# A twelve-stage decoder on eight cores: softmax normalization moved ahead of the transposes, factor softmaxes of q and k joined, residuals added by matmul, first loads on two queues

## The chip, the cores and the metric

The kernel runs on all 8 cores of one Trainium2 chip. Each core works on 4 of 32 batch entries and nothing passes between cores. A time is device microseconds of the slowest core. A core has a tensor engine (PE, its weight loads are PEld), a vector engine (DVE), a scalar engine (ACT), a GpSimd engine (POOL) and a sync engine (SP). Each engine works through its own list of instructions in order; semaphores join them.

## The reference, cut to what matters

x is (32, 128, 128): 32 sequences of 128 tokens of width 128; the context has 77 tokens of width 128. Four layers of three blocks each follow each other. Each block's result is added to x and the sum is normalized (mean and variance over the 128 features):

```python
x = _layernorm(x + _L0_attn_ref(x, ...))     # 12 such lines: attention, cross attention, feed-forward, for layers 0 to 3
```

Four kinds of block matter here.

- The first attention (stage `l0a`) and the kernelized attention (`l2a`), worked on in groups of two entries.
- The wide attentions: `l1a` (16 heads of 64, a window of 32 tokens) and `l1x` (16 heads of 64, over the 77 context tokens). Both are softmax(q k) v, then an output projection.
- The factor transformer (`l3x`): 8 heads of 16. In `_mhla`, A = softmax(K / 2)ᵀ V and B = softmax(Q / 2) A; both softmaxes run over the 16 features of a head, and in the first of two such attentions a mask is added to Q. It has three normalizations of its own, each of a residual sum.
- Others are computed beside these in the same way before and after the change.

## The kernel before, in words

Every stage is a set of generators, one for each engine and each lane or batch entry. At each `yield` a generator gives up its engine; the lists in `ORDER` say, for each engine, which stage's generator takes the next step (`l1a0*2` is two steps of lane 0 of `l1a`). So the order of the work is written out by hand. An instruction that waits holds up all that stands behind it on its engine, other lanes' work included. Stages overlap where the lists let them. Two lanes (even and odd entries) have four PSUM banks each; in `l3x` all four entries run at once, each on two banks.

**Start.** `sync_program` issues all first loads on SP (L2428) in the order that `first_loads` gives: identity, x, the three weights of `l0a`, `cols`, `rows` (7 bias rows of 128 on 96 partitions, 336 KB), `const` (279 KB), the context, mask, wide rows, the weights of `l0x`, then the large weights of `l1a` and the ternary matrices. `first_steps` on DVE waits for `cols`, `rows` and x, and splits the first bias row into three bf16 parts (`split_rows`, L2467 to L2477). PE needs that part for its bias matmul (L2400), and only then may ACT read q, k and v. The `constants` program, one step of DVE's list and its first, converts two constants and splits the other six rows; it stands before the first step of `l0a`.

**Wide attentions** (`wide_head_attention`). For each entry PE projects q, k and v (L1126, L1136, L1146) and makes the scores in `CHUNKS`, four of four heads in `l1a` and three of 6, 6 and 4 heads in `l1x`. DVE takes the maximum of each (L1412), ACT the exponentials into `e` (L1317), PE transposes them (`weigh`, L1183), ACT copies the transposes to `w` (L1324), and PE multiplies by v (L1193) into the banks `PV`. The weights are not normalized at this point. Instead `normalize_turned` sums `e` over the keys (L1420) and inverts the sum (L1422); POOL spreads the reciprocals over 64 columns a head (L1100, written over `qT`); PE transposes these (L1205) into the banks `RT`; ACT copies them to `oT` (L1335, `turned_sums`); and DVE multiplies the product by them (L1428). PE makes the output projection (L1238) from `oT`.

**Factor stage** (`FactorHeads`, `factor_transformer`). q and k lie in buffers of their own. On DVE `dve_low` takes the maximum over each head's 16 features of k, adds the mask to q in the first attention, takes q's maximum, and subtracts both (L2045 to L2056). ACT makes two exponentials (L2029, L2031). `dve_normalize`, called once for k and once for q, sums, inverts and multiplies (L2066, L2068, L2070). PE makes A (L2000), turns q (L2004), makes B (L2011), and after a block transpose on DVE (L2080) the output projection (L2018). `add` on DVE adds the residual (L2213) ahead of the statistics; `scale` writes the normalized y (L1666, L1672). A last addition makes y + x (L2248).

**Grouped stages.** `Residual.dve_stats` (L321) adds x to the result of `l0a` and `l2a` on DVE ahead of the statistics; `dve_write` writes the new x (L334).

## Time and profile before

| | |
|---|---|
| three runs | 491.19, 504.92, 521.94 us, median 504.92 |
| the profiled execution | 488.27 us |
| span of its slowest core | 486.5 us |
| spans of the cores | 478.5 to 486.5 us |
| instructions on that core | 8464 |
| PE, DVE, ACT, POOL busy | 402.5, 331.6, 230.5, 132.9 us |

The span runs from the first to the last instruction of the slowest core; 1.8 us of the execution's own time lie around it. Busy times overlap between engines. On this core `l0a` runs until about 30 us, `l1a` from about 103 to 170, `l1x` to about 228, `l3a` to about 417, `l3x` from about 409 to 467, and the last stage to the end. A matmul's length contains its way through the array, so many matmuls in a row overlap: the time that a row gives for a merged group (x8) is that from the first start to the last end.

### The profile page before, as it was taken

How to read it: one execution, taken by the hardware profiler on the slowest of the kernel's cores; microseconds unless marked ns; L12 is line 12 of the kernel's file. 1: busy time of each engine (PE TensorE's matmuls, PEld its weight loads, DVE VectorE, ACT ScalarE, POOL GpSimd, SP SyncE). 2: the span in 40 equal slices, each digit the busy share in tenths (PEclk: the TensorE clock that was granted, in tenths of full speed). 3: DMA queues.
4: the chain of work that ended last, by engine and by line, in shares of the span. 5: the costliest groups of instructions: out<-in, count | busy, mean ns of one | idle time of the engine just before them, and what ended most of it. 6: DMA issues, size and time to landing. Idle time of an engine off the chain costs nothing.

```text
span 486.5 us, 8464 instructions; the slowest of 8 cores (478.5 to 486.5 us)
## 1 busy us (share of the span) xinstructions
PE 402.5 (83%) x2920; PEld 317.6 (65%) x2920; DVE 331.6 (68%) x962; ACT 230.5 (47%) x666; POOL 132.9 (27%) x235
## 2 busy tenths in 40 slices
PE   3469789989999899998477697899999998687645
PEld 2236468867887787876256455689888988565313
DVE  2989847755656645479985668475657466899686
ACT  1328755368758467586232379842212213224232
POOL 4234120120335315434572433200000020112333
PEclk9669955999999999999755989999999999989655
DMA  7704000012000020000150060130021000000000
GB/s 171 255 8 92 1 0 2 1 58 118 2 1 0 2 82 1 1 1 2 40 212 1 0 260 2 44 131 1 0 67 36 1 1 1 1 0 1 1 0 22
DMA packets 10128, 19.75 MB, mean 41 GB/s; under 512 B 2502, under 2 KB 6534, under 8 KB 9574
## 3 DMA queue, kind: packets, MB, share of 16 engines
q1 hardware_dynamic: 10086, 19.22, 12.5%
q8 instruction: 23, 0.38, 0.3%
q14 instruction: 19, 0.16, 0.1%
HBM read 18.95 MB, written 0.26 MB: 40 GB/s over the span
## 4 chain that ended last, share of the span: by engine, by line
PE 61%; DVE 18%; ACT 12%; issue 5%; SPq 1%; DMA 1%; DVEq 1%; POOL 1%; POOLq 0%; ACTq 0%
PE bank L861 5%; PE bank L1136 4%; PE bank L1146 4%; PE bank L1126 4%; PE bank L1238 4%; PE bank L849 4%; PE bank L850 4%; PE bank L1167 3%; PE bank L597 3%; PE bank L1218 3%; PE bank L610 2%; ACT l1a_e L1317 2%; PE bank L1156 2%; ACT l0x_e L700 1%; SPq L2428 1%
## 5 line engine op out<-in xcount | busy, mean ns | idle before, releaser
L943 DVE TENSOR_TENSOR l2f_h<-l2f_sg,bank 128x256 f32<-128x256 f32 x32 | 12.9, 417 | 17.8 <-ACT l2f_sg L894 17.7
L894 ACT ACTIVATE l2f_sg<-bank 128x256 f32<-128x256 f32 x32 | 11.4, 383 | 23.6 <-PE bank L850 23.5
L849 PE MATMUL bank<-l2f_xT,l2f_w_l2f_w 128*128 128x256 f32 x64 | 19.4, 384 | 0.1
L861 PEld LDWEIGHTS bank<-l2f_w_l2f_w,l2f_h 128*128 128x128 f32 x128 | 17.6, 191 | 2.5 <-issue 0.9
L1317 ACT ACTIVATE l1a_e<-bank,l1a_top 128x128 f32<-128x128 f32 x64 | 17.6, 404 | 3.2 <-DVE l1a_top L1412 3.2
L850 PE MATMUL bank<-l2f_xT,l2f_w_l2f_w 128*128 128x256 f32 x64 | 19.0, 379 | 0.0
L861 PE MATMUL bank<-l2f_w_l2f_w,l2f_h 128*128 128x128 f32 x128 | 18.5, 277 | 0.4 <-DVE l2f_h L943 0.4
L1414 DVE TENSOR_TENSOR l3a_w<-bank,w_const 128x512 f32<-128x512 f32 x16 | 10.0, 684 | 11.4 <-PE bank L1167 11.4
L700 ACT ACTIVATE l2x_e<-l2x_e,l2x_top 128x77 f32<-128x77 f32 x64 | 16.9, 355 | 0.9 <-DVE l2x_top L737 0.8
L1317 ACT ACTIVATE l1x_e<-bank,l1x_top 128x77 f32<-128x77 f32 x64 | 14.6, 372 | 5.1 <-DVE l1x_top L1412 5.1
L527 POOL TENSOR_TENSOR l0x_kspread<-l0x_kT,w_const 128x1232 f32<-128x1232 f32 x4 | 9.2, 2297 | 25.4 <-ACT l0x_kT L679 25.4
L1677 POOL TENSOR_SCALAR l3a_n_ve<-l3a_n_mv 128x1 f32<-128x1 f32 x4 | 0.9, 224 | 53.0 <-DVE l3a_n_mv L1660 53.0
L1412 DVE TENSOR_REDUCE l1a_top<-bank 128x4 f32<-128x512 f32 x16 | 10.2, 680 | 7.0 <-PE bank L1172 6.9
L1218 PE MATMUL bank<-l3a_v,l3a_w 128*128 128x65 f32 x128 | 14.9, 275 | 0.1
L1218 PEld LDWEIGHTS bank<-l3a_v,l3a_w 128*128 128x128 f32 x128 | 14.6, 192 | 0.3 <-issue 0.3
L700 ACT ACTIVATE l0x_e<-bank,l0x_top 128x77 f32<-128x77 f32 x64 | 14.3, 355 | 0.8 <-DVE l0x_top L737 0.8
L1309 ACT ACTIVATE l3a_v<-bank 128x512 f32<-128x512 f32 x8 | 4.7, 598 | 20.4 <-PE bank L1146 20.4
L527 POOL TENSOR_TENSOR l2x_kspread<-l2x_kT,w_const 128x1232 f32<-128x1232 f32 x4 | 9.0, 2260 | 15.8 <-ACT l2x_kT L679 15.8
L850 PEld LDWEIGHTS bank<-l2f_xT,l2f_w_l2f_w 128*128 128x128 f32 x64 | 12.2, 190 | 1.6
L1677 POOL TENSOR_SCALAR l2f_res_ve<-l2f_res_mv 128x2 f32<-128x2 f32 x2 | 0.5, 232 | 44.0 <-DVE l2f_res_mv L1660 44.0
L597 PE MATMUL bank<-l0x_kspread,l0x_q 128*128 128x462 f32 (+1 forms) x24 | 11.7, 573 | 0.4 <-DVE l0x_q L755 0.3
L1428 DVE TENSOR_TENSOR l1a_oT<-bank,l1a_oT 128x512 f32<-128x512 f32 x8 | 5.5, 689 | 9.3 <-ACT l1a_oT L1335 8.7
(526 smaller groups left out, 1271.5 us busy)
## 6 DMA issues: line engine op xcount, KB each, us to landing
l2x_fb<-in_fside SPq DMA_DIRECT2D x4, 616.0 KB, 7.4
l2f_w_l2f_w<-in_l2f_w SPq DMA_DIRECT2D x1, 2048.0 KB, 8.5
w_l1a_qkv<-in_l1a_qkv SPq DMA_DIRECT2D x1, 1536.0 KB, 9.7
l1x_w_l1x_wkv<-in_l1x_wkv SPq DMA_DIRECT2D x1, 1024.0 KB, 6.3
l2f_w_l2f_w<-in_l2f_w SPq DMA_DIRECT2D x1, 1024.0 KB, 10.5
l1f_w_l1f_wide<-in_l1f_wide SPq DMA_DIRECT2D x1, 960.0 KB, 4.6
w_l1a_out<-in_l1a_out SPq DMA_DIRECT2D x1, 512.0 KB, 11.1
w_l1f_w<-in_l1f_w SPq DMA_DIRECT2D x2, 256.0 KB, 10.9
```

What stands on the lines that cost most here:

```text
L527: pool.tensor_tensor(kspread[:, p], kT[:, p, :].unsqueeze(1).to_broadcast([P, HEADS, S2]), core.mask_h8.unsqueeze(2).to_broadcast([P, HEAD ...
L597: last = pe.matmul(out, q[:, p, :], kspread[:, p, h0:h1, :], start=True, stop=not masked)
L700: last = act.activation(e[:, p, h, :], src, ACT.Exp, bias=top[:, p, h:h + 1])
L849: pe.matmul(pg(c, p)[0:m, :], wg, res.xT[:, p, :], start=True, stop=True)
L850: pe.matmul(pu(c, p)[0:m, :], wu, res.xT[:, p, :], start=True, stop=True).then_inc(hidden_done[p], 1)
L861: last = pe.matmul(ybank(y, p)[:, b * D:(b + 1) * D], h[:, p, c % buffers, b * T:(b + 1) * T], w, start=(k == 0 and b == 0), stop=(k == le ...
L1126: last = pe.matmul(bank[p][Q[half]][:, (c % 4) * T:(c % 4 + 1) * T], wq[:, c * 128:(c + 1) * 128], xT[:, p, :], start=True, stop=True)
L1136: last = pe.matmul(bank[p][KB[half]][:, (c % 4) * K:(c % 4 + 1) * K], wk[:, c * 128:(c + 1) * 128], src, start=True, stop=True)
L1146: pe.matmul(bank[p][V[half]][0:K, :], src, wv[:, half * 512:(half + 1) * 512], start=True, stop=True).then_inc(v_done, 1)
L1218: last = pe.matmul(bank[p][OB[c]][:, (h - h0) * (HD + 1):(h - h0 + 1) * (HD + 1)], w[:, p, place[h], :], v[:, p, h, :], start=True, stop=True)
L1238: last = pe.matmul(bank[p][Y][:, 0:D], (oT[:, p] if soft else oT)[:, c, :], wo[:, c, :], start=(c == 0), stop=(c == 7 and not bias_row))
L1317: last = act.activation(e[:, p, h, :], scores_in(p, c)[:, h - h0, :], ACT.Exp, bias=top[:, p, h:h + 1])
```

## The change

- **Wide softmaxes.** `normalize_weights` sums, inverts and multiplies each chunk of `e` in place on DVE. `weigh` transposes a chunk once it is normalized. The reciprocals' spread on POOL, their transposes on PE, and DVE's products with the turned reciprocals are gone. `values` on ACT copies the product of weights and v to `oT`.
- **Factor softmaxes.** q and k lie beside each other in one buffer, and in PSUM too (`pair`); one maximum, one subtraction, one exponential, one sum, one reciprocal and one product serve both. In the first attention the mask is added on PE, by a bf16 matmul with the identity.
- **Residuals on PE.** In `l0a`, `l2a` and `l3x` x or y is added by a matmul with the identity into the same PSUM sum; statistics and normalization read PSUM. In `l3x` POOL makes x + b3 ahead of time, and the last `scale` adds it.
- **First loads.** Seven of the loads are issued by ACT before its other work: `cols`, the first bias row, the context, `const`, the other six rows, mask and wide rows. The others stay on SP. The other rows count in the same group as `const`, so who waits for `const` waits for both. The split of the other rows is six steps instead of one, four of them ahead of the first step of `l0a`.
- **Order.** The lists of all four engines are written anew.

```diff
@@ -315,11 +317,12 @@
-    def dve_stats(self, dve, p, y, ready, value):
+    def pe_add(self, pe, p, ps, stop):
+        return pe.matmul(ps[:, 0:GT], self.core.ident, self.x(p).rearrange("p g d -> p (g d)"), start=False, stop=stop)
...
+    def dve_stats(self, dve, p, total, ready, value):
...
-        self.st.x_ready(dve, p * G + G - 1)
-        dve.tensor_tensor(self.r[:, p], y, self.x(p), ALU.add).then_inc(self.sum_ready, 1)
-        self.dve_moments(dve, p)
+        self.norm.dve_moments(dve, p, p + 1, total)
@@ -328,10 +331,10 @@
-    def dve_write(self, dve, p):
+    def dve_write(self, dve, p, total):
...
-            dve.tensor_scalar(self.core.x[:, p * G + b, :], self.r[:, p, b, :], self.norm.mv[:, p, b, 0:1],
+            dve.tensor_scalar(self.core.x[:, p * G + b, :], total[:, b, :], self.norm.mv[:, p, b, 0:1],
@@ -397,8 +400,8 @@
-            last = pe.matmul(pv[p][:, at], aT16[:, p, at], v16[:, p, at], start=True, stop=True)
-        last.then_inc(y_done, 1)
+            pe.matmul(pv[p][:, at], aT16[:, p, at], v16[:, p, at], start=(b == 0), stop=False)
+        res.pe_add(pe, p, pv[p], True).then_inc(y_done, 1)
@@ -1091,16 +1092,6 @@
-            if soft:
-                yield
...
-                pool.wait_ge(inverted, count(t))
-                for k in range(2):
-                    pairs, of = whole[:, p, 4 * k:4 * k + 4, :], rinv[:, p, 8 * k:8 * k + 8]
-                    last = pool.tensor_copy(pairs.rearrange("p f (a d) -> p (f a) d" if cross else "p f (a d) -> p a f d", a=2),
-                                            of.unsqueeze(2).to_broadcast([P, 8, HD]) if cross else
-                                            of.rearrange("p (a f) -> p a f", a=2).unsqueeze(3).to_broadcast([P, 2, 4, HD]))
-                last.then_inc(spread, 1)
@@ -1176,7 +1167,8 @@
-                pe.wait_ge(exped, count(t, NC, max(chunk_of(4 * c + 3), EB[c])))
+                pe.wait_ge(e_ready, count(t, NC, chunk_of(4 * c + 3)))
+                pe.wait_ge(exped, count(t, NC, EB[c]))
@@ -1193,19 +1185,6 @@
-                if half == 0:
-                    yield
-                    pe.wait_ge(spread, count(t))
-                    for k in range(2):
-                        if k and RT[k] == RT[0]:
-                            pe.wait_ge(rT_ready, count(t, 2, 0))
-                        else:
-                            pe.wait_ge(w_ready, count(t, 4, EB.index(RT[k])))
-                        for at in range(4):
-                            last = pe.transpose(bank[p][RT[k]][:, at * T:(at + 1) * T], whole[:, p, 4 * k + at, :], core.ident)
-                        last.then_inc(r_turned, 1)
-                        if k == 0:
-                            yield
@@ -1325,15 +1301,15 @@
-        def turned_sums(t):
+        def values(t):
...
-                act.wait_ge(r_turned, count(t, 2, half))
-                act.activation(oT[:, p, 4 * half:4 * half + 4, :].rearrange("p c t -> p (c t)"), bank[p][RT[half]][:, :],
-                               ACT.Copy).then_inc(rT_ready, 1)
+                act.wait_ge(o_done, count(t, 2, half))
+                act.activation(oT[:, p, 4 * half:4 * half + 4, :].rearrange("p c t -> p (c t)"), bank[p][PV[half]][:, :],
+                               ACT.Copy).then_inc(oT_ready, 1)
@@ -1415,17 +1391,18 @@
-        def normalize_turned(t):
-            dve.wait_ge(exped, count(t, NC, NC - 1))
-            dve.tensor_reduce(sums[:, p, :], e[:, p], AX.X, ALU.add).then_inc(summed, 1)
-            dve.wait_ge(summed, count(t))
-            dve.reciprocal(rinv[:, p, :], sums[:, p, :]).then_inc(inverted, 1)
-            for half in range(2):
-                yield
-                dve.wait_ge(rT_ready, count(t, 2, half))
-                dve.wait_ge(o_done, count(t, 2, half))
-                heads = oT[:, p, 4 * half:4 * half + 4, :].rearrange("p c t -> p (c t)")
-                dve.tensor_tensor(heads, bank[p][PV[half]][:, :], heads, ALU.mult).then_inc(oT_ready, 1)
+        def normalize_weights(t):
+            for c, (h0, h1) in enumerate(CHUNKS):
+                if c:
+                    yield
+                dve.wait_ge(exped, count(t, NC, c))
+                dve.tensor_reduce(sums[:, p, h0:h1], e[:, p, h0:h1, :], AX.X, ALU.add).then_inc(summed, 1)
+                dve.wait_ge(summed, count(t, NC, c))
+                dve.reciprocal(rinv[:, p, h0:h1], sums[:, p, h0:h1]).then_inc(inverted, 1)
+                yield
+                dve.wait_ge(inverted, count(t, NC, c))
+                dve.tensor_tensor(e[:, p, h0:h1, :], e[:, p, h0:h1, :],
+                                  rinv[:, p, h0:h1].unsqueeze(2).to_broadcast([P, h1 - h0, K]), ALU.mult).then_inc(e_ready, 1)
@@ -1990,18 +1967,21 @@
-            last = pe.matmul(self.area(t, k)[0:rows, :], rhs, w[:, :], start=True, stop=True)
+            add_mask = self.masked and k == 1
+            last = pe.matmul(self.area(t, k)[0:rows, :], rhs, w[:, :], start=True, stop=not add_mask)
+            if add_mask:
+                pe.matmul(self.by_head(self.area(t, k)), self.core.identb[:, :],
+                          self.core.diagb[:, :].unsqueeze(1).to_broadcast([P, self.H, self.E]), start=False, stop=True)
...
-        pe.wait_ge(self.k_ready, n)
+        pe.wait_ge(self.ready, n)
...
-        pe.matmul(self.area(t, 2), self.k[0:self.K, t, :], self.v[0:self.K, t, :], start=True, stop=True).then_inc(self.a_done, 1)
+        pe.matmul(self.area(t, 2), self.qk[0:self.K, t, 1, :], self.v[0:self.K, t, :], start=True, stop=True).then_inc(self.a_done, 1)
...
-        pe.wait_ge(self.q_ready, t + 1)
-        pe.transpose(self.area(t, 0), self.q[:, t, :], self.core.ident).then_inc(self.q_turned, 1)
+        pe.transpose(self.area(t, 0), self.qk[:, t, 0, :], self.core.ident).then_inc(self.q_turned, 1)
@@ -2012,11 +1992,11 @@
-    def pe_output(self, pe, t):
+    def pe_output(self, pe, t, before):
...
+        pe.matmul(self.area(t, 0), self.core.ident, before, start=True, stop=False)
...
-            last = pe.matmul(self.area(t, 0), self.rows[:, t, u, 0, :], self.wo[:, u, :],
-                             start=(u == 0), stop=(u == 1))
+            last = pe.matmul(self.area(t, 0), self.rows[:, t, u, 0, :], self.wo[:, u, :], start=False, stop=(u == 1))
...
-        act.wait_ge(self.k_low, n)
-        act.activation(self.k[0:self.K, t, :], self.k[0:self.K, t, :], ACT.Exp, scale=0.5).then_inc(self.k_exp, 1)
-        act.wait_ge(self.q_low, n)
-        act.activation(self.q[:, t, :], self.q[:, t, :], ACT.Exp, scale=0.5).then_inc(self.q_exp, 1)
+        act.wait_ge(self.low, n)
+        act.activation(self.qk[:, t].rearrange("p k d -> p (k d)"), self.qk[:, t].rearrange("p k d -> p (k d)"), ACT.Exp,
+                       scale=0.5).then_inc(self.exped, 1)
...
-        n, K = t + 1, self.K
+        n = t + 1
...
-        k_src, q_src = self.area(t, 2)[0:K, :], self.area(t, 1)
-        dve.tensor_reduce(self.top[0:K, t, 1, :], self.by_head(k_src), AX.X, ALU.max).then_inc(self.k_top, 1)
-        if self.masked:
-            dve.tensor_tensor(self.by_head(self.q[:, t, :]), self.by_head(q_src),
-                              self.core.diag_mask.unsqueeze(1).to_broadcast([P, self.H, self.E]), ALU.add).then_inc(self.q_masked, 1)
-            dve.wait_ge(self.q_masked, n)
-            q_src = self.q[:, t, :]
-        dve.tensor_reduce(self.top[:, t, 0, :], self.by_head(q_src), AX.X, ALU.max).then_inc(self.q_top, 1)
-        dve.wait_ge(self.k_top, n)
-        dve.tensor_tensor(self.by_head(self.k[0:K, t, :]), self.by_head(k_src),
-                          self.top[0:K, t, 1, :].unsqueeze(2).to_broadcast([K, self.H, self.E]), ALU.subtract).then_inc(self.k_low, 1)
-        dve.wait_ge(self.q_top, n)
-        dve.tensor_tensor(self.by_head(self.q[:, t, :]), self.by_head(q_src),
-                          self.top[:, t, 0, :].unsqueeze(2).to_broadcast([P, self.H, self.E]), ALU.subtract).then_inc(self.q_low, 1)
...
-    def dve_normalize(self, dve, t, j):
...
-        n, rows = t + 1, self.K if j else P
-        at, exped, summed, inverted, ready = ((self.q, self.q_exp, self.q_sum, self.q_inv, self.q_ready),
-                                              (self.k, self.k_exp, self.k_sum, self.k_inv, self.k_ready))[j]
-        tot, of = self.tot[0:rows, t, j, :], self.by_head(at[0:rows, t, :])
-        dve.wait_ge(exped, n)
-        dve.tensor_reduce(tot, of, AX.X, ALU.add).then_inc(summed, 1)
-        dve.wait_ge(summed, n)
-        dve.reciprocal(tot, tot).then_inc(inverted, 1)
-        dve.wait_ge(inverted, n)
-        dve.tensor_tensor(of, of, tot.unsqueeze(2).to_broadcast([rows, self.H, self.E]), ALU.mult).then_inc(ready, 1)
+        top, src = self.top[:, t, :], self.by_head(self.pair(t))
+        dve.tensor_reduce(top, src, AX.X, ALU.max).then_inc(self.top_ready, 1)
+        dve.wait_ge(self.top_ready, n)
+        dve.tensor_tensor(self.both(t), src, top.unsqueeze(2).to_broadcast([P, 2 * self.H, self.E]), ALU.subtract).then_inc(self.low, 1)
...
+    def both(self, t):
+        return self.by_head(self.qk[:, t].rearrange("p k d -> p (k d)"))
...
+    def dve_normalize(self, dve, t):
+        n, tot = t + 1, self.tot[:, t, :]
+        dve.wait_ge(self.exped, n)
+        dve.tensor_reduce(tot, self.both(t), AX.X, ALU.add).then_inc(self.summed, 1)
+        dve.wait_ge(self.summed, n)
+        dve.reciprocal(tot, tot).then_inc(self.inverted, 1)
+        dve.wait_ge(self.inverted, n)
+        dve.tensor_tensor(self.both(t), self.both(t), tot.unsqueeze(2).to_broadcast([P, 2 * self.H, self.E]), ALU.mult).then_inc(self.ready, 1)
@@ -2126,6 +2100,10 @@
+        core.wait_load(pool, "l3x")
+        st.x_ready(pool, t)
...
+        pool.tensor_tensor(xb[:, t], core.x[:, t:t + 1, :], w["b3x"].unsqueeze(1), ALU.add).then_inc(xb_ready, 1)
...
-        pe.matmul(area(t, 0), zT[:, t, :], w["l3x_d2"][:, :], start=True, stop=True).then_inc(f_done, 1)
+        pe.matmul(area(t, 0), core.ident, y[:, t, 0, :], start=True, stop=False)
+        pe.matmul(area(t, 0), zT[:, t, :], w["l3x_d2"][:, :], start=False, stop=True).then_inc(f_done, 1)
...
-        def add(k, before, ready):
+        def moments(k, ready):
...
-            dve.tensor_tensor(s[:, t], area(t, 0).unsqueeze(1), before, ALU.add).then_inc(y_summed[k], 1)
-            dve.wait_ge(y_summed[k], n)
-            norms[k].dve_moments(dve, t, n, s[:, t])
+            norms[k].dve_moments(dve, t, n, area(t, 0).unsqueeze(1))
...
-            norms[k].dve_centre(dve, t, n, s[:, t], s[:, t], w[f"g{k + 1}"]).then_inc(y_centred[k], 1)
+            norms[k].dve_centre(dve, t, n, s[:, t], area(t, 0).unsqueeze(1), w[f"g{k + 1}"]).then_inc(y_centred[k], 1)
...
+            if k == 2:
+                dve.wait_ge(xb_ready, n)
+                norms[k].dve_scale(dve, t, n, r[:, t], s[:, t], xb[:, t, 0, :]).then_inc(sum_ready, 1)
+                return
...
-            add(k, y[:, t] if k else x_t, m.y_done)
+            moments(k, m.y_done)
...
-        add(2, y[:, t], f_done)
+        moments(2, f_done)
...
-        dve.wait_ge(y_ready[2], n)
-        dve.tensor_tensor(r[:, t], y[:, t], x_t, ALU.add).then_inc(sum_ready, 1)
...
-    core.rows = core.load_first("rows", [PARTS, len(ROWS), D], "first")
+    core.rows = core.sb("w_rows", [PARTS, len(ROWS), D])
+    core.load(core.rows[:, 0:1, :], d["rows"][:, 0:1, :], "first", core.first_loads)
...
-    early = core.first_loads[:2] + core.stages[0].loads + core.first_loads[2:]
-    core.load(core.cT[:, :, 0:S2], core.dram["cT"], "ctx", early)
-    late = []
...
+    x, beside, late = core.first_loads[:2], core.first_loads[2:4], []
+    core.load(core.cT[:, :, 0:S2], core.dram["cT"], "ctx", beside)
+    beside += core.first_loads[4:]
+    core.load(core.rows[:, 1:, :], core.dram["rows"][:, 1:, :], "const", beside)
...
-            core.load(core.w[name][:], core.dram[name], group, early)
+            core.load(core.w[name][:], core.dram[name], group, beside)
...
-    return early + core.stages[1].loads + late
+    return x + core.stages[0].loads + core.stages[1].loads + late, beside
...
+        if k + 1 < PARTS // 32:
+            yield
...
-        split_rows(core, dve, slice(1, len(ROWS)), 5, core.filled)
+        dve.tensor_copy(core.diagb[:, :], core.diag_mask)
+        yield
+        yield from split_rows(core, dve, slice(1, len(ROWS)), 5, core.filled)
@@ -2601,6 +2588,8 @@
+            for tile, dram, group in beside:
+                act.dma_start(tile, dram).then_inc(core.loaded[group][0], 16)
...
```

The first words of the new lists:

```diff
@@ ORDER @@
...
-        l0a0*2 l0x0 l0a1 l0x1 l0a1 l0a0 l0a1 l0a0*3 l0x0 l0a1 l0x0 l0a1*2 l0x0 l0x1 l0x0 l0x1 l0x0*2 l0x1*2
+        l0a0*2 l0a1 l0x0 l0a1 l0a0 l0a1 l0a0*2 l0a1 l0x1 l0a0 l0a1 l0x0 l0x1 l0x0*3 l0x1 l0x0*3 l0x1*4 l0x0*4
...
-        constants l0a0 l0a1 l0x1 l0a0*2 l0a1 l0a0*3 l0a1 l0a0 ternary l0a1 l0a0 ternary l0a1 l0a0*2 l0a1*2
+        constants*4 l0a0 l0a1 l0a0*2 l0a1 l0a0 l0a1 l0x0 l0a0 l0a1 l0a0*2 ternary l0a1*2 constants l0a1 l0a0
...
```

## Rows read from the trace of the kernel before

**Rows 1.** The page, busy us (share of the span) and instructions of an engine.

```profile
PE 402.5 (83%) x2920; PEld 317.6 (65%) x2920; DVE 331.6 (68%) x962; ACT 230.5 (47%) x666; POOL 132.9 (27%) x235
```

**Rows 2.** Stretches: from:to, length, busy us (x instructions), granted clock, DMA share, GB/s.

```profile
14.00:30.00 16.00, 6.18 (x26) 3.77 (x25) 13.81 (x35) 4.23 (x13) 5.58 (x4) 0.61 0.50 165
105.00:170.00 65.00, 62.13 (x574) 50.33 (x573) 37.05 (x68) 45.17 (x137) 20.80 (x30) 1.00 0.09 34
170.00:226.00 56.00, 52.11 (x439) 43.84 (x439) 33.10 (x73) 40.99 (x120) 22.43 (x37) 1.00 0.06 19
420.00:442.00 22.00, 16.04 (x87) 12.59 (x87) 20.59 (x86) 5.82 (x25) 3.94 (x10) 0.92 0.00 1
442.00:461.00 19.00, 14.07 (x60) 9.01 (x60) 14.48 (x56) 6.41 (x22) 6.55 (x16) 0.80 0.00 0
```

**Rows 3.** Timeline, 0 to 18 us: start, length, instruction, count, [idle before, releaser].

```profile
3.99 0.42 SPq L2428 DMA_DIRECT2D w_const<-in_const  x1
...
6.29 1.19 PE L375 MATMUL bank<-l0a_xT,l0a_w_l_wq 128*128 128x256 f32 x2 [0.56 <-ACT l0a_xT L316]
...
9.60 0.23 DVE L2460 CAST ident<-w_ident 128x128 f16<-128x128 f32 x1 [7.70 <-DMA w_rows<-in_rows]
...
11.68 0.28 PE L2400 MATMUL bank<-bias_parts,pick 96*128 96x256 bf16 x1 [2.48 <-DVE bias_parts L2477]
...
13.33 0.47 ACT L415 ACTIVATE l0a_q<-bank,w_cols 128x256 f32<-128x256 f32 x1
...
15.61 0.95 DVE L2472 TENSOR_TENSOR w_rows<-w_rows,bias_parts 32x768 f32<-32x768 f32 x1
...
17.17 0.29 DVE L433 TENSOR_SCALAR l0a_q<-l0a_q 128x256 f16<-128x256 f32 x1
```

**Rows 4.** DMA issues before 60 us: size, us from issue to landing.

```profile
w_rows<-in_rows SPq DMA_DIRECT2D x1, 336.0 KB, 6.1
...
w_const<-in_const SPq DMA_DIRECT2D x1, 279.0 KB, 6.2
```

**Rows 5.** Groups by line, 100 to 172 us: busy, mean ns, idle before.

```profile
L1412 DVE TENSOR_REDUCE l1a_top<-bank 128x4 f32<-128x512 f32 x16 | 10.2, 680 | 7.0 <-PE bank L1172 6.9
...
L1428 DVE TENSOR_TENSOR l1a_oT<-bank,l1a_oT 128x512 f32<-128x512 f32 x8 | 5.5, 689 | 9.3 <-ACT l1a_oT L1335 8.7 <-PE bank L1193 0.4 <-issue 0.2
```

**Rows 6.** Timeline, 118 to 142 us.

```profile
123.64 1.22 DVE L1412 TENSOR_REDUCE l1a_top<-bank 128x4 f32<-128x512 f32 x2
...
129.74 2.25 DVE L1420 TENSOR_REDUCE l1a_sums<-l1a_e 128x16 f32<-128x2048 f32 x1
...
133.56 1.09 PE L1205 MATMUL bank<-w_ident,l1a_qT 128*128 128x128 f32 x8
```

**Rows 7.** Timeline of DVE, 428 to 438 us.

```profile
427.75 0.28 DVE L2045 TENSOR_REDUCE l3x_top<-bank 96x8 f32<-96x128 f32 x1
...
428.55 0.27 DVE L2066 TENSOR_REDUCE l3x_tot<-l3x_q 128x8 f32<-128x128 f32 x1
...
429.09 0.29 DVE L2070 TENSOR_TENSOR l3x_q<-l3x_q,l3x_tot 128x128 f32<-128x128 f32 x1
...
429.30 0.28 DVE L2066 TENSOR_REDUCE l3x_tot<-l3x_k 96x8 f32<-96x128 f32 x1
...
432.46 0.28 DVE L2213 TENSOR_TENSOR l3x_s<-bank,w_x 128x128 f32<-128x128 f32 x1
...
432.77 0.29 DVE L1656 BATCH_NORM_STATS2 l3x_n_bn<-l3x_s 128x6 f32<-128x128 f32 x1
...
433.93 0.77 DVE L2080 STREAM_TRANSPOSE l3x_rows<-bank 128x256 f32<-128x256 f32 x2
...
434.63 0.30 DVE L1666 SCALAR_TENSOR_TENSOR l3x_s<-l3x_s,l3x_n_mv,l3x_w_l3x_wide 128x128 f32<-128x128 f32 x1
```

**Rows 8.** Timeline, 450 to 474 us.

```profile
460.26 0.80 PE L2176 MATMUL bank<-l3x_w_l3x_d,l3x_zT 96*128 96x128 f32 x2 [0.36 <-ACT l3x_zT L2204]
```

**Rows 9.** The residual addition at L321: min/median/max ns, first to last start.

```profile
L321 DVE TENSOR_TENSOR l0a_r<-bank,w_x x2: 415/420/425, 23.7 to 30.1; 128x256 f32<-128x256 f32 x2
```

177 lines of the change are left out of this document (90 added, 87 removed).

## The prediction

> **What bounds the kernel now.** I read the page first, for the busy shares: PE has the most work, DVE is second, and no engine is full [rows 1]. So the stages were read one by one in the table of stretches [rows 2]. Three kinds of stretch touch the change. At the start (14 to 30 us) DVE is the full engine, 13.81 of 16 us, while PE works 6.18 at a granted clock of 0.61. In the two wide softmax attentions (105 to 170 and 170 to 226 us) PE works 62.13 of 65 and 52.11 of 56 us at a granted clock of 1.00 (2.4 GHz); DVE has 37.05 and 33.10 us of work there. In the factor stage DVE is full first (20.59 of 22 us), and in its last 19 us no engine is.
>
> The timeline of the start shows why DVE is the gate [rows 3]. It is idle until 9.60 us, when `w_rows` lands; that load was issued eighth on the one queue and took 6.1 us [rows 4]. The split of the first bias row lasts until PE's bias matmul at 11.68; PE had then waited for it 2.48 us, since 9.20. ACT has the first q at 13.33 us, but DVE is still splitting the other bias rows and takes up that q only at 17.17.
>
> **The change, part by part.** The sum is made against the profiled execution, 488.27 us (span 486.5). The median of the three runs shown, 504.92, lies 16.65 us above it, and the fastest of them, 491.19, lies 2.9 above.
>
> *Start.* The two queues issue at the same time, and only 48 KB of rows (a seventh of 336) gate the first split. `cols` and that slice should land with x, at about 5 us, and the split of 2.0 us (9.60 to 11.65) ends by about 7.1; PE then makes the bias matmul at 9.2 instead of 11.68, and ACT can have q some 2.5 us earlier. What gates DVE next is `const` and the other rows, then four steps, which now stand first in DVE's list. The last subtraction, which began at 15.61 us, and the copy behind it move to later; what stays took from 11.65 to 15.61, and a small cast is added: 4.2 us. `const` took 6.2 us from its issue at 4.0, so it landed by 10.2 [rows 3, 4]. I let the new group of two land at 10, so the first q is taken up at 14.2 instead of 17.2: **3 us**. Bounds: 0 if the group lands 3 us later, 5 if it lands with the first q. What is late next is the chain of l0a itself. ACT's list gets seven issues of some 0.42 us ahead of its first work, 3 us; x lands only at about 5 us, so they cost nothing, and 1 us if the table load comes behind x.
> The rows show the 16 DMA engines 0.50 busy still between 14 and 30 us [rows 2]. The Trainium skill (Trainium Kernel Development and Optimization, Key Constraints) says that loads issued from SP, ACT and POOL run on the same 16 engines, and that several issuers save only issue time; by that alone the start would give only the issue time, and const is issued only 1.5 to 2 us sooner. That is the second rival's first half.
>
> *Wide softmaxes.* Eight transposes of the reciprocals go from each of eight items (four in each attention). Eight of them take PE 1.09 us [rows 6]: −8.7 us on the engine that has 114.2 of 121 us full. POOL's spread goes too (129.74 to 133.56 us is the way from the sum over it to the transposes) [rows 6]; it was in the shadow of the other lane, so it counts nothing. The ACT copies stay in number and size. DVE loses a 2.25 us sum and two products of 0.69 per item, and gains for each of four quarters a sum, a reciprocal and a product. For 128x512 the nearest row is the maximum, 0.68 us, or 1.22 for two in a row, so 0.54 from start to start [rows 5, 6]. A reciprocal with its waits is some 0.25 us: the 0.75 us of a normalization in the factor stage less its sum of 0.28 and the 0.20 from its product to the next start [rows 7]. A quarter costs 0.68 + 0.25 + 0.54 = 1.5 us, an item 6.0 against 2.25 + 0.25 + 1.38 = 3.9. DVE gains 2.1 us an item in the first attention, 8 us over 65; less in the second, whose rows are 77 wide: I take 1.2, 5 us over 56. Then DVE is at 45 of 65 and 38 of 56 us, still below PE.
> What is new on the path: a quarter's transposes wait for its product, 1.5 us after its exponentials, instead of for the exponentials. PE's list is in order, so if PE stands there, the other lane's projections stand behind it. For most quarters PE has the other lane's work. The gain at the end is that the last copy no longer waits for sum, spread, transposes and a copy. PE's idle time is 6.8 us in the two stretches; I add 1.7 us to it, half of one quarter's wait for each of the two lanes in each stage (4 x 0.43). Sum **7 us**; bounds −4 (a quarter's wait of 1.5 bare in each of eight items, 12, against 8.7) and 10.
>
> *Factor stage.* In the full stretch DVE instructions follow each other by their start times [rows 7]. Four low steps of the second attention take 427.75 to 428.55, 0.80 us; a normalization takes 428.55 to 429.30, 0.75. An instruction over 128x256 is given by the block transposes: two in 0.70 from start to start, 0.35, and about 0.42 long when the next depends on it. So the joined low steps take 0.42 + 0.03 + 0.35 = 0.80: nothing in the second attention, 0.2 in the first, where the mask's addition goes to PE. The joined normalization holds two instructions of 0.35 in place of 0.20 each, so 0.75 + 0.30 = 1.05 instead of 1.50: 0.45, twice an item. Each residual addition goes: 432.46 to 432.77, 0.31, three an item, and the last one too. That is 0.2 + 0.90 + 0.93 + 0.3 = 2.3 us an item, 9.3 of the stage. About 60% lies in the stretch where DVE is full (all eight normalizations, at least six of the additions): 6 us. In the last 19 us the path goes PE, ACT, PE [rows 8], so what DVE saves counts little, and each addition removed (0.31) is replaced by a matmul with the identity in front of the last product: 0.2 to 0.4 at the low clock. I count that as equal. PE gets four small matmuls an item, some 16 x 0.15 = 2.4 us, beside 16.04 of 22 us of its own in the full stretch. POOL's new sum of x and bias is off the path; POOL has 3.94 of 22 us. Sum **6 us**; bounds 1 (a chain of latency, not of DVE's work) and 9.3.
>
> *Residuals of l0a and l2a.* An addition of 0.42 us goes from DVE four times; a 128x256 matmul of 0.6 (two in 1.19) comes on PE just in front of the statistics [rows 3, 9]. Both lie in one chain: +0.1 to −0.1 each, **0**. Bounds −1 and +1. The lists of all engines are written anew; no row prices that, so it is a part of the range only.
>
> **Sum.** 3 + 7 + 6 = 16 us: 488.3 − 16 = 472.3 for an execution like the profiled one; a plain run stood 2.9 above it at best, which gives **475**.
>
> **The rivals.**
> *Slower: PE stands at the new wait.* PE's list reaches a quarter's transposes while DVE still has sum, reciprocal and product before it. It decides from the point at which PE stands for 1.09 us an item; then the gain of the attentions is gone. Where all quarters but the first are bare, that is 3 x 1.5 x 4 + 2 x 1.5 x 4 = 30 us, less 8.7 and less the 9 of start and factor stage: +12, so 488.3 + 12 + 2.9 = 503. For it: ACT, with 45.17 of 65 us of work, and DVE would work by turns in one lane. Against it: two lanes, and DVE and ACT each under 75% of the stretch. Chance 0.07 (0.05 beyond 2%).
> *Weak: no gain at the start, and a factor stage of latency.* Both queues share engines, const lands at 13 us, 0; the factor stage gives 1 to 2; the attentions give 6: 8 us, 488.3 − 8 + 2.9 = 483. For it: the DMA share of 0.50, and the last 19 us, in which no engine is full. Chance 0.25.
> *More: all three at their good bounds,* 5 + 10 + 9 = 24 us: 467. For it: the low clock between 442 and 461 us (0.80), at the start (0.61), which a denser list of PE would shorten. The Trainium skill (TensorE: Matmul & The Clock Gate, Part 1) has the clock at half rate by default and released by activity; the two levels 1.2 and 2.4 GHz agree with 0.61 being a mixture. Chance 0.08.
>
> **How the numbers follow.** Forecast 0.60, weak 0.25, more 0.08, slower 0.07. 2% of the time is about 10 us, about what a measurement tells from no change. Faster by more: the forecast, the good case, and a little of the weak one, 0.69. Within 2%: the rest of the weak case and 0.02 of the slower, 0.26. Slower by more: 0.05. The range reaches from the good case, with one us to spare, 466, to the weak case and beyond it to no gain (488.3 + 2.9), 491. It leaves out most of the slower rival and a share of the low end.
>
> **What would show it.** Start: the first split ends near 7 us and the first q16 begins near 14. Attentions: no transposes of reciprocals, PE idle in them still under 10 us in all, DVE near 83 us; PE waiting for the products of `e` by more than a few us would speak for the slower rival. Factor stage: DVE's work falls by some 10 us, and the stretch from the first factor projection to the last statistics by 6; if DVE's work falls and the stretch stays, it was latency. The prediction is wrong if the idle time of PE grows by more than the 8.7 us that it loses in work, or if the start moves by less than 1 us.

## The result, and the profile after

Every time, range and ratio below leaves out the runs in which the cores of one die were slower than the others at a lower granted clock, or the whole run was over 1.5% above the fastest of its kernel, such as the 504.92 and 521.94 us of the kernel before.

The changed kernel takes 471.72 us (median of 4 runs, 471.09 to 472.82). In the same session the kernel before took 488.18 and 491.19. The ratio is 0.9635, with a 95% interval of 0.9575 to 0.9696. The forecast was 475 with a range of 466 to 491.

The first session's runs of the kernel before are slower than most of its later ones. Its medians in the three later sessions are 485.95 (6 runs, 482.84 to 488.49), 485.42 (2 runs) and 484.49 (9 runs, 483.64 to 490.30). Against these the gain is 13 to 14 us, and that is the better estimate of what the change is worth: two variants below that run as fast as the changed kernel have ratios of 0.973 and 0.974 within their own session, 13 us. The profiled executions give 488.27 and 471.09, 17.2 us. The changed kernel was timed in the first session only, so the experiments below are set beside its 471.72 us by absolute time, and each ratio is against the kernel before in the same session. A difference of 1 or 2 us in such a time says little alone. The lengths of stages say more: from the first query projection of l1a to that of l1x, all eight cores take 62.0 or 62.1 us in the changed kernel, and 61.9 to 62.1 in the eight variants, timed in two later sessions, that leave l1a and the loads alone.

The page of the changed kernel, busy us by engine and the two load queues (q10 is ScalarE's, new):

```profile
PE 393.4 (84%) x2889; PEld 314.7 (67%) x2892; DVE 334.7 (71%) x951; ACT 230.5 (49%) x658; POOL 126.7 (27%) x223
...
q1 hardware_dynamic: 9008, 18.23, 11.7%
q10 hardware_dynamic: 1190, 0.99, 0.8%
```

PE lost 9.1 us of work, POOL 6.2, and DVE gained 3.1 [rows 1]. The two profiled cores that those pages show (core 5 before, core 6 after) both have a long stretch of low granted clock between about 60 and 85 us, of unequal length, and core 6 after has another behind 200 us. So where stages are compared I take core 3 of the kernel before (span 478.9) and core 1 of the changed one (462.9), which lack them. The difference of their spans is 16.0 us.

These are the clean cores, and the time is that of the slowest. Before, the eight spans are 478.5 to 480.2 us on five cores and 482.6, 482.7 and 486.5 on three. After, four are 462.9 to 463.7 and four are 468.0 to 469.1. The slower four reach l1a 1.7 to 4.1 us later than core 1, and lose 2.3 to 3.9 us more in l1x, where their granted clock falls. So less than the 16.0 us of the clean cores reaches the time of the whole kernel.

First or last starts of the same instruction in both, us:

| event | before | after | difference | since the line above |
|---|---|---|---|---|
| DVE takes up the first q of l0a | 17.3 | 14.3 | −3.0 | −3.0 |
| first scores of l0x | 30.3 | 27.7 | −2.6 | +0.4 |
| first gates of l0f | 68.2 | 68.3 | +0.1 | +2.7 |
| first query projection of l1a | 97.6 | 94.6 | −3.0 | −3.1 |
| first query projection of l1x | 163.5 | 156.6 | −6.9 | −3.9 |
| last output projection of l1x | 227.5 | 215.5 | −12.0 | −5.1 |
| last scores of l2x | 290.8 | 276.1 | −14.7 | −2.7 |
| first gates of l2f | 304.4 | 294.3 | −10.1 | **+4.6** |
| first query projection of l3a | 347.7 | 339.0 | −8.7 | +1.4 |
| first factor projection (l3x) | 403.6 | 395.2 | −8.4 | +0.3 |
| end | 478.9 | 462.9 | −16.0 | −7.6 |

The two wide attentions and the factor stage each gave something, and between the last scores of l2x and l3a 6.0 us were lost again. The start's 3.0 us are gone by the first gates of l0f, and as much comes back before l1a. The code between those lines is the same in both kernels, so this is the new lists or the clock, and it was not taken apart. The stretches of the two wide attentions and the two halves of the factor stage follow: from:to, length, busy us (x instructions) of PE, PEld, DVE, ACT and POOL, granted clock, DMA share, GB/s. The kernel before, core 3:

```profile
97.60:163.50 65.90, 63.01 (x580) 51.21 (x580) 37.97 (x72) 45.35 (x137) 21.12 (x31) 1.00 0.12 33
163.50:227.50 64.00, 59.35 (x504) 50.09 (x505) 40.44 (x90) 42.74 (x124) 24.46 (x40) 1.00 0.06 17
403.60:440.00 36.40, 27.17 (x157) 21.46 (x157) 32.82 (x137) 13.19 (x46) 5.52 (x14) 0.95 0.00 1
440.00:478.90 38.90, 20.82 (x90) 11.46 (x90) 30.09 (x107) 10.58 (x27) 13.77 (x36) 0.68 0.03 8
```

The changed kernel, core 1:

```profile
94.60:156.60 62.00, 58.98 (x551) 47.68 (x550) 48.02 (x107) 45.43 (x137) 20.04 (x29) 1.00 0.10 36
156.60:215.50 58.90, 54.27 (x475) 47.10 (x474) 43.50 (x108) 42.77 (x124) 18.37 (x29) 1.00 0.06 18
395.20:428.00 32.80, 27.05 (x176) 21.69 (x176) 28.04 (x90) 13.27 (x39) 6.08 (x15) 1.00 0.00 1
428.00:462.90 34.90, 20.64 (x101) 12.47 (x99) 26.54 (x93) 10.17 (x25) 14.01 (x37) 0.76 0.03 8
```

Read length less PE's work: 2.89 and 4.65 us of idle before, 3.02 and 4.63 after. PE's idle time did not change, and the attentions became shorter by just the work that PE lost, 4.03 and 5.08 us. DVE's work rose by 10.1 and 3.1 us and almost nothing waited for it. On the slower four cores of the changed kernel l1a is as long, 62.0, but l1x takes 61.2 to 62.8 us, against 64.0 or 64.1 on all eight cores before. Core 6:

```profile
160.70:221.90 61.20, 57.01 (x475) 49.67 (x475) 43.93 (x110) 43.00 (x124) 18.37 (x29) 0.94 0.06 17
```

The same 475 matmuls take 57.01 us there, at a granted clock of 0.94, instead of 54.27 at 1.00. The waits of PE in the wide attentions (core 6; the columns are the total, the number of times, and the longest):

```profile
PE bank L1185 <- ACT l1x_w L1300: 2.7, 2, 2.4
...
PE bank L1175 <- DVE l1a_e L1404: 0.5, 1, 0.5
```

L1175 is the transposes of the weights, L1404 the new product. The new wait costs 0.5 us in all.

### The profile page after: what moved, and what is told of

Read it like the earlier page. It is cut to its first block, busy times and chain, and to the rows that moved or that the text cites. A ratio compares the mean times of both kernels' runs of the same rounds, so it can differ in the third digit from the quotient of the medians.

```text
span 469.1 us, 8372 instructions; the slowest of 8 cores (462.9 to 469.1 us)
## 1 busy us (share of the span) xinstructions
PE 393.4 (84%) x2889; PEld 314.7 (67%) x2892; DVE 334.7 (71%) x951; ACT 230.5 (49%) x658; POOL 126.7 (27%) x223
## 4 chain that ended last, share of the span: by engine, by line
PE 68%; ACT 12%; DVE 12%; issue 4%; DMA 2%; SPq 1%; POOL 0%; POOLq 0%; DVEq 0%; PEldq 0%; ACTq 0%; PEld 0%
PE bank L864 5%; PE bank L1117 5%; PE bank L1127 5%; PE bank L1214 5%; PE bank L1137 5%; PE bank L852 4%; PE bank L853 4%; PE bank L1158 4%; PE bank L1197 3%; PE bank L613 3%; ACT l0x_e L703 2%; PE bank L1185 2%; PE bank L1175 2%; ACT l2x_e L703 2%; PE bank L630 2%
## 5 line engine op out<-in xcount | busy, mean ns | idle before, releaser
L897 ACT ACTIVATE l2f_sg<-bank 128x256 f32<-128x256 f32 x32 | 11.6, 384 | 27.0 <-PE bank L853 26.8
L852 PE MATMUL bank<-l2f_xT,l2f_w_l2f_w 128*128 128x256 f32 x64 | 20.4, 403 | 0.2
L853 PE MATMUL bank<-l2f_xT,l2f_w_l2f_w 128*128 128x256 f32 x64 | 20.0, 395 | 0.0
L1293 ACT ACTIVATE l1a_e<-bank,l1a_top 128x128 f32<-128x128 f32 x64 | 18.4, 418 | 2.4 <-DVE l1a_top L1388 2.4
L864 PEld LDWEIGHTS bank<-l2f_w_l2f_w,l2f_h 128*128 128x128 f32 x128 | 18.4, 196 | 1.3
L1293 ACT ACTIVATE l1x_e<-bank,l1x_top 128x77 f32<-128x77 f32 x64 | 14.9, 372 | 4.8 <-DVE l1x_top L1388 4.8
L703 ACT ACTIVATE l0x_e<-bank,l0x_top 128x77 f32<-128x77 f32 x64 | 14.7, 364 | 3.8 <-DVE l0x_top L740 3.6
L1300 ACT ACTIVATE l1a_w<-bank 128x512 f32<-128x512 f32 x16 | 9.3, 639 | 9.1 <-PE bank L1175 9.1
L613 PE MATMUL bank<-w_ident,l2x_e 128*77 128x128 f32 x64 | 10.4, 313 | 3.5 <-ACT l2x_e L703 3.4
L613 PE MATMUL bank<-w_ident,l0x_e 128*77 128x128 f32 x64 | 10.0, 313 | 3.6 <-ACT l0x_e L703 3.6
L1654 POOL TENSOR_SCALAR l1x_n_ve<-l1x_n_mv 128x1 f32<-128x1 f32 x8 | 1.9, 235 | 40.1 <-DVE l1x_n_mv L1637 40.1
L613 PEld LDWEIGHTS bank<-w_ident,l2x_e 128*77 128x77 f32 x64 | 8.5, 172 | 5.6 <-ACT l2x_e L703 4.3
## 6 DMA issues: line engine op xcount, KB each, us to landing
w_l1a_qkv<-in_l1a_qkv SPq DMA_DIRECT2D x1, 1536.0 KB, 10.1
```

The lines of the kernel that those rows point to most:

```text
L613: last = pe.transpose(bank[p][c][0:S2, j * T:(j + 1) * T], e[:, p, 4 * j + c, :], core.ident)
L703: last = act.activation(e[:, p, h, :], src, ACT.Exp, bias=top[:, p, h:h + 1])
L852: pe.matmul(pg(c, p)[0:m, :], wg, res.xT[:, p, :], start=True, stop=True)
L853: pe.matmul(pu(c, p)[0:m, :], wu, res.xT[:, p, :], start=True, stop=True).then_inc(hidden_done[p], 1)
L864: last = pe.matmul(ybank(y, p)[:, b * D:(b + 1) * D], h[:, p, c % buffers, b * T:(b + 1) * T], w, start=(k == 0 and b == 0), stop=(k == le ...
L1293: last = act.activation(e[:, p, h, :], scores_in(p, c)[:, h - h0, :], ACT.Exp, bias=top[:, p, h:h + 1])
```

## The experiments

Each is the changed kernel with one thing edited. The letters of the theories are those of each expectation: A is mostly the prediction's working.

**One queue.** All first loads issued by SyncE, with the split of the rows kept.

```
-    return x + core.stages[0].loads + core.stages[1].loads + late, beside
+    return x + core.stages[0].loads + beside + core.stages[1].loads + late, []
```

> The changed kernel, but SP issues all first loads, in about the order of before (x, the weights of l0a, cols, the first bias row, context, const, the other rows, mask, wide rows, the weights of l0x); the split in six steps and all lists stay. Theory A (the two queues start the l0a chain 3 us sooner and that reaches the end): 2 to 4 us slower than the changed kernel's 471.7, so 474 to 476. Theory B (the few us of the start are absorbed in l0x and l0f, where the trace shows the first gates of l0f at 68.3 us in both kernels): 471 to 473.

Measured: 474.22 us (471.71 to 475.12, 4 runs), ratio 0.9744 (0.9661 to 0.9828), +2.5 us. Timeline of its start (core 0):

```profile
6.51 1.19 PE L378 MATMUL bank<-l0a_xT,l0a_w_l_wq 128*128 128x256 f32 x2 [0.56 <-ACT l0a_xT L318]
...
9.21 0.42 PE L2378 MATMUL bank<-bias_parts,pick 96*128 96x256 bf16 x1
...
13.65 0.68 PE L587 MATMUL bank<-w_cT,l0x_w_l0x_wk 128*128 128x77 f32 x2 [3.60 <-DMA l0x_w_l0x_wp<-in_l0x_wp]
...
14.87 0.29 DVE L436 TENSOR_SCALAR l0a_q<-l0a_q 128x256 f16<-128x256 f32 x1
```

and that of the changed kernel (core 6), with both queues:

```profile
7.65 0.22 DVE L2460 CAST bias_parts<-w_rows 32x128 bf16<-32x128 f32 x1
...
9.97 1.22 PE L378 MATMUL bank<-l0a_xT,l0a_w_l_wq 128*128 128x256 f32 x2 [3.58 <-DMA l0a_w_l_wv<-in_l_wv]
...
10.71 0.23 DVE L2472 CAST identb<-w_ident 128x128 bf16<-128x128 f32 x1 [2.85 <-DMA w_rows<-in_rows]
...
12.69 0.42 PE L2378 MATMUL bank<-bias_parts,pick 96*128 96x256 bf16 x1
...
14.74 0.29 DVE L436 TENSOR_SCALAR l0a_q<-l0a_q 128x256 f16<-128x256 f32 x1
```

What follows: with two queues the weights of l0a land later (PE begins at 9.97, not 6.51), so PE makes the bias matmul at 12.69 where one queue has it at 9.21; both are ready by the time DVE is through its casts. On core 0, the best of the eight, one queue with the **split of the rows** has the first q at 14.87 us, as early as two queues have it. Further down the second queue counts: with one, PE stands 3.60 us for l0x's weights. Over all eight cores, first starts:

| event, us | before | one queue | changed kernel |
|---|---|---|---|
| first q of l0a taken up | 15.3 to 17.3 | 14.9 to 16.9 | 14.3 to 15.4 |
| second q of l0a taken up | 17.4 to 18.4 | 17.7 to 19.7 | 15.5 to 16.9 |
| first scores of l0x | 29.8 to 30.9 | 30.0 to 32.0 | 27.7 to 29.1 |

So the split without the second queue wins little at the first q and nothing at the second or at the scores of l0x. The second queue without the split was not run.

**Put the transposes back on PE**, eight an item in both attentions, with nobody waiting for them.

```
                 last.then_inc(o_done, 1)
+                spare = ((1, 1) if cross else (1, 3))[half]
+                pe.wait_ge(w_ready, count(t, 4, EB.index(spare)))
+                for at in range(4):
+                    pe.transpose(bank[p][spare][:, at * T:(at + 1) * T], whole[:, p, 4 * half + at, :], core.ident)
```

> The changed kernel with eight transposes more on PE in every item of the two wide attentions, into banks that are free there, nobody waits for them: the PE work of the removed transposes, put back without their chain. Theory A (PE's work is what bounds these stages): 8 x 1.09 = 8.7 us slower, 480. Theory B (the shorter chain from sum to product gave the gain, PE has slack now): 0 to 3 us slower, 472 to 475.

Measured: 481.19 us (477.02 to 482.13, 8 runs), ratio 0.9891 (0.9846 to 0.9936), +9.5 us. The two stages on core 2, where the granted clock stays at 1.00:

```profile
95.90:159.80 63.90, 62.61 (x582) 50.83 (x581) 47.82 (x107) 45.80 (x137) 20.99 (x29) 1.00 0.11 34
159.80:222.60 62.80, 58.68 (x507) 50.36 (x507) 44.16 (x110) 42.91 (x124) 18.41 (x31) 1.00 0.05 17
```

PE has 8.0 us more of work there than in the changed kernel, and the stages are 1.9 and 3.9 us longer, 5.8 together; the rest filled PE's idle time. On the other seven cores l1a is as long and l1x takes 64.4 to 67.3 us, at a lower clock. So PE's work is what these stages follow, shown from the other side, but that the end moved by 9.5 for a forecast of 8.7 is in part the clock.

**No normalization.** The sums, reciprocals and products of the wide attentions are left out, and the transposes wait for the exponentials.

```
-                pe.wait_ge(e_ready, count(t, NC, chunk_of(4 * c + 3)))
-                pe.wait_ge(exped, count(t, NC, EB[c]))
+                pe.wait_ge(exped, count(t, NC, max(chunk_of(4 * c + 3), EB[c])))
-                dve.tensor_reduce(sums[:, p, h0:h1], e[:, p, h0:h1, :], AX.X, ALU.add).then_inc(summed, 1)
...
-                dve.tensor_tensor(e[:, p, h0:h1, :], e[:, p, h0:h1, :],
```

> The changed kernel without the normalization of the weights in the two wide attentions: DVE's sums, reciprocals and products are left out, and the transposes wait for the exponentials alone. Theory A (the new wait costs PE under 2 us, DVE's work is beside PE's): 0 to 2 us faster, 470 to 472. Theory B (PE stands at the products): 5 to 12 us faster, 460 to 467.

Measured: 469.96 us (468.87 to 471.80, 4 runs), ratio 0.9686, −1.8 us; the result of this kernel is not normalized. Its first attention, in the columns above (core 0):

```profile
95.00:157.00 62.00, 59.69 (x559) 48.64 (x558) 24.72 (x60) 45.50 (x138) 20.52 (x29) 1.00 0.11 36
```

DVE has 24.72 us there in place of 48.02, and l1a takes 61.0 us from its first query projection to that of l1x (94.8 to 155.8) in place of 62.0. DVE's 23 us of work were worth 1 us of time. In l1x the shortest core takes 58.1 in place of 58.9.

**The work kept, the wait gone.** The product goes to a tile that nobody reads.

```
-                dve.tensor_tensor(e[:, p, h0:h1, :], e[:, p, h0:h1, :],
+                dve.tensor_tensor(unused[:, p, 0:h1 - h0, :], e[:, p, h0:h1, :],
```

> The changed kernel with all of DVE's normalization work kept, but the products written to a tile that nobody reads; the transposes take the weights as they are and wait for the exponentials alone. The wait is gone, the work is not. Theory A: within 1 us of the changed kernel, and within 1 us of the kernel without the work. If the wait is what costs: as fast as the kernel without the work, 460 to 467. If DVE's load is what costs: as slow as the changed kernel.

Measured: 470.53 us (469.85 to 471.75, 4 runs), ratio 0.9693, −1.2 us, no more than the scatter. Here l1a takes 61.5 or 61.6 us on all cores in place of 62.0, and l1x 58.8 at best in place of 58.9. So the wait alone costs some 0.5 us and the wait and the work together 1 to 2. PE hardly stands at the new wait, and the slower rival is excluded.

**The factor stage as before** (class `FactorHeads` and its calls of the kernel before, its extra steps back in VectorE's list).

```
-        self.qk, self.v, self.top, self.tot, self.am, self.qT, self.rows = buffers
+        self.q, self.k, self.v, self.top, self.tot, self.am, self.qT, self.rows = buffers
...
-    def pe_output(self, pe, t, before):
+    def pe_output(self, pe, t):
-        pe.matmul(self.area(t, 0), self.core.ident, before, start=True, stop=False)
```

> The changed kernel with the whole factor stage as before: q and k in softmaxes of their own, mask, residuals and the last sum on DVE; DVE's list has the two normalizations next to each other where the changed list has one. Theory A (DVE's work in the full stretch is what is saved): 5 to 8 us slower than 471.7, so 477 to 480. Theory B (the stage is a chain of latency): 0 to 3 us slower, 472 to 475.

Measured: 478.40 us (477.96 to 478.67, 3 runs), ratio 0.9858 (0.9816 to 0.9901), **+6.7 us**. The stage from its first projection to the end of the kernel (the last feed-forward stage is in it), on cores 0 and 1:

```profile
401.10:473.90 72.80, 45.67 (x246) 31.61 (x247) 62.48 (x243) 24.19 (x72) 19.86 (x50) 0.85 0.02 4
401.60:475.90 74.30, 49.35 (x247) 34.66 (x247) 62.47 (x243) 24.19 (x72) 19.86 (x50) 0.79 0.02 4
```

It takes 72.8 us on six of the eight cores and 74.3 and 74.6 on two, where the clock is lower. The changed kernel takes 67.6 to 67.8 on all eight, the kernel before 75.3 on core 3. So the stage's own code is worth 5.1 us, and 6.6 or more where the clock falls with it; the other 2.5 of the 7.6 us belong to what this run does not undo, the new lists or the clock (0.81 on core 3 before, 0.85 here).

**Only the factor stage's residuals on DVE**, its softmaxes joined as changed.

```
-        pe.matmul(self.area(t, 0), self.core.ident, before, start=True, stop=False)
+            dve.tensor_tensor(s[:, t], area(t, 0).unsqueeze(1), y[:, t] if k else x_t, ALU.add).then_inc(y_summed[k], 1)
```

> The changed kernel with the three residuals of the factor stage added on DVE ahead of the statistics instead of by a matmul with the identity; the softmaxes stay joined, and so does the sum of x and bias on POOL. Theory A (by DVE's work: 0.93 us an item, about 6 of 12 in the full stretch): 1.5 to 3 us slower, 473 to 475. Theory B (addition and matmul trade evenly in the chain): 471 to 472.5.

Measured: 474.29 us (473.24 to 475.42, 4 runs), ratio 0.9764 (0.9705 to 0.9822), +2.6 us. The stage takes 69.3 to 69.6 us on seven cores and 70.7 on one, 1.6 to 1.9 more than the changed kernel's. So of the stage's 5.1 us some 1.6 to 1.9 are the residuals and the rest the joined softmaxes and the last sum.

**Both grouped residuals on DVE** (l0a and l2a).

```
-        self.norm.dve_moments(dve, p, p + 1, total)
+        self.st.x_ready(dve, p * G + G - 1)
+        dve.tensor_tensor(self.r[:, p], total, self.x(p), ALU.add).then_inc(self.sum_ready, 1)
+        self.dve_moments(dve, p)
```

> The changed kernel with the residuals of l0a and l2a added on DVE as before (four additions of 0.42 us), without the four matmuls of 128x256. Both theories put this at nothing: 471 to 472.5. If DVE's reading of the sum in PSUM costs or if PE's added matmul does, it is faster by up to 1 us.

Measured: 474.91 us, but from 471.97 to 477.68 in 3 runs, ratio 0.9753 (0.9623 to 0.9884). The expected 471 to 472.5 was probably missed, and the end is unclear; the two were taken apart below.

**The middle in the old order**: the steps of l1f, l2a, l2x and l2f in the order of the kernel before, in the places that the new lists give to these stages.

```
-        l2x0*4 l2x1 l2x0 l2x1 l2x0*3 l2x1 l2x0 l2x1*4 l2x0 l2x1*2 l2f0*4 ...
+        (the same stages' steps, in the sequence of the kernel before)
```

> The changed kernel with the steps of l1f, l2a, l2x and l2f in the order that the kernel before has among themselves, on all four engines, in the places of the new lists. The traces have l2x, unchanged in its code, 4 us longer in the changed kernel between its last scores and the first gates of l2f, at the low clock. Theory A (the new order of these steps lost it): 2 to 4 us faster than 471.7, 468 to 470. Theory B (it follows from elsewhere, the order was made for the new times): the same or up to 5 us slower, 471 to 477.

Measured: 473.06 us (473.04 to 473.31, 4 runs), ratio 0.9747 (0.9719 to 0.9776), +1.3 us. The way from the last scores of l2x to the first gates of l2f fell from 18.2 to 15.5 us on five cores and to 13.5 or 13.6, that of the kernel before, on three; but that from the last output of l1x to the first projection of l2a rose from 11.6 to 15.6 (core 3). Theory A as I had put it here (468 to 470, the old order wins the time back) falls; that the new order lengthens the tail is borne out.

The 4.6 us lost behind l2x's last scores were then read from the timeline. The changed kernel, core 1, PE and ACT:

```profile
277.16 1.97 PE L613 MATMUL bank<-w_ident,l2x_e 128*77 128x128 f32 x16 [0.20 <-ACT l2x_e L703]
282.02 1.14 PE L613 MATMUL bank<-w_ident,l2x_e 128*77 128x128 f32 x4 [2.89 <-ACT l2x_e L703]
...
277.86 4.10 ACT L703 ACTIVATE l2x_e<-l2x_e,l2x_top 128x77 f32<-128x77 f32 x16 [0.58 <-DVE l2x_top L740]
281.87 2.50 ACT L711 ACTIVATE l2x_eT<-bank 77x512 f32<-77x512 f32 x5
...
276.10:282.00 5.90, 2.84 (x21) 2.27 (x19) 4.99 (x12) 5.32 (x23) 2.88 (x8) 1.00 0.89 367
282.00:294.30 12.30, 10.65 (x92) 7.00 (x93) 5.82 (x15) 6.30 (x14) 1.42 (x5) 0.64 0.17 70
```

and the kernel before, core 3, at the same place:

```profile
294.86 0.81 PE L627 MATMUL bank<-l2x_eT,l2x_v 96*32 96x128 f32 x16 [0.45 <-ACT l2x_eT L708]
...
290.80:304.40 13.60, 9.80 (x113) 7.04 (x112) 9.14 (x24) 11.23 (x38) 4.10 (x10) 1.00 0.00 0
```

The new list of ACT takes all 16 exponentials of the last item before it copies the turned weights of the item before (`l2x_eT`). PE stands 2.89 us, and what it waits for is the last of these exponentials, since its own new list has the last item's first transposes ahead of the products of the item before. Behind that idle time the granted clock is 0.64 on average (the lower level, 1.2 GHz, from 282 us), and four transposes take 1.14 us where in the line above 16 took 1.97. The idle time is only in part new: the two stretches of the changed kernel hold 4.71 us of it in all, the one of the kernel before 3.80, in smaller pieces. So of the 4.6 us lost 0.9 are more idle time, and 3.7 are PE's work, 13.49 us at the lower clock where it was 9.80. Theory T: the order of this tail is the loss.

**l2x's tail in the old order**, 16 steps on each of the lists of PE, ACT and DVE; ACT's list:

```
-        ... l2x0*3 l2x1*4 l2x0*4 l2x1 l2x0 l2x1*2 l2x0*2 l2x1*3
+        ... l2x0*3 l2x1*2 l2x0*4 l2x1 l2x0 l2x1 l2x0*2 l2x1*6
```

> The changed kernel with the steps of the last two items of the l2x attention in the order of the kernel before, on TensorE, ScalarE and VectorE (16 steps on each list, in the places that the new lists give to l2x); everything else as changed. In the changed kernel ScalarE takes all 16 exponentials of the last item (4.10 us from 277.86) before it copies the turned weights of the item before it, TensorE stands for 2.89 us until 282.02, and the granted clock is at half speed behind that (a group of four transposes takes 1.14 us, where 16 took 1.97). Theory T, the end of l2x gave back what the change had won: the 2.9 us of idle go and the half clock with them, the stretch from the last l2x scores to the first gates of l2f falls from 18.2 to about 14 us, and the time from 471.7 to 467 to 469. Rival U, the half clock comes anyway (as it did in the run with the order of the whole middle taken from before): the stretch falls only to 15.5 us or so and the time is 469 to 471. Rival V, the end of l2x is hidden behind something later: no change, 471 to 472.5.

Measured: 471.54 us (469.75 to 472.88, 6 runs), ratio 0.9729 (0.9707 to 0.9751): no gain, as Rival V had it, but not by its reason. The timeline (core 5; PE, POOL, DVE) says why:

```profile
282.89 1.08 PE L631 MATMUL bank<-l2x_eT,l2x_v 96*32 96x128 f32 x16 [3.98 <-POOL l2x_v L541]
...
281.54 0.22 POOL L1655 TENSOR_SCALAR l2x_n_ve<-l2x_n_mv 128x1 f32<-128x1 f32 x1 [5.08 <-DVE l2x_n_mv L1638]
281.84 0.58 POOL L1657 TENSOR_TENSOR l2x_n_rstd<-l2x_n_ve,w_const 128x1 f32<-128x1 f32 x1
282.39 0.86 POOL L541 TENSOR_TENSOR l2x_v<-l2x_v_raw,ones_sq 77x128 f32<-77x128 f32 x2
...
280.62 0.28 DVE L765 TENSOR_TENSOR l2x_r<-l2x_y,l2x_xb 128x128 f32<-128x128 f32 x1
```

ACT now copies in time, and PE stands 3.98 us for the spread values instead. POOL's list, which I had left as it was, has them behind the variance of the previous item, and that waits for DVE's statistics at 281.27, which the old order of DVE puts behind the sums. The wait was not removed, it changed its owner; the stretch is 18.8 us. The kernel before has the values spread ahead of that variance (POOL, 291.57 before 296.50). A list that changes all four engines together was not tried, so Theory T stands neither shown nor excluded.

**The same with 28 steps of DVE's list.**

```
-        ... l2x0*3 l2x1*9 l2x0 l2x1 l2x0 l2x1 l2x0*2 l2x1 l2x0 l2x1 l2f0 l2x1 l2f0 l2x0 ...
+        ... l2x0*3 l2x1*2 l2x0 l2x1*4 l2x0*2 l2x1*4 l2x0 l2x1 l2x0 l2x1 l2x0*2 l2x1 l2f0 l2x1 l2f0 l2x1 ...
```

> The same with VectorE's last 28 steps of l2x in the order of before in place of its last 16 (on TensorE and ScalarE the two kernels are the same). Theory T: as in the run beside it, 467 to 469, since TensorE waits for ScalarE there and not for VectorE. If VectorE's order carries it, the two differ by more than 1 us.

Measured: 471.60 us (471.43 to 472.26, 5 runs), ratio 0.9736 (0.9722 to 0.9750), the same wait of 3.98 us for POOL.

**The residual of l0a alone on DVE.**

```
+        if self.st.name != "l0a":
+            self.norm.dve_moments(dve, p, p + 1, total)
+            return
+        dve.tensor_tensor(self.r[:, p], total, self.x(p), ALU.add).then_inc(self.sum_ready, 1)
```

> The changed kernel with the residual of l0a alone added on VectorE as before (the two matmuls of ident with x gone, two additions of 0.42 us back); l2a and all else as changed. Theory R, the residual of l0a was under-priced at 0: the first scores of l0x begin 2 to 3 us later (31 us in place of 28 to 29) as in the run with both residuals on VectorE, and the time is 473.5 to 475. Rival S, what that run lost was scatter or l2a's: 471 to 472.5 here.

Measured: 472.58 us (471.68 to 476.12, 6 runs), ratio 0.9772 (0.9744 to 0.9800), +0.9 us. The end is near Rival S's, the start is Theory R's. DVE, POOL and PE of this kernel (core 1), and the normalization's line with min/median/max ns:

```profile
26.43 2.53 DVE L342 TENSOR_SCALAR w_x<-l0a_r,l0a_res_mv,l0a_res_rstd 128x128 f32<-128x128 f32 x2
...
26.36 2.26 POOL L535 TENSOR_TENSOR l0x_kspread<-l0x_kT,w_const 128x1232 f32<-128x1232 f32 x1
...
28.85 0.45 PE L643 MATMUL bank<-w_ident,w_x 128*128 128x128 f32 x1 [2.92 <-DVE w_x L342]
...
L342 DVE TENSOR_SCALAR w_x<-l0a_r,l0a_res_mv,l0a_res_rstd x4: 334/422/2277, 26.4 to 34.9; 128x128 f32<-128x128 f32 x4
```

and the changed kernel (core 1), where the same normalization reads the bank, not `l0a_r`:

```profile
24.46 2.26 POOL L530 TENSOR_TENSOR l0x_kspread<-l0x_kT,w_const 128x1232 f32<-128x1232 f32 x1
...
24.53 0.73 DVE L337 TENSOR_SCALAR w_x<-bank,l0a_res_mv,l0a_res_rstd 128x128 f32<-128x128 f32 x2
...
L337 DVE TENSOR_SCALAR w_x<-bank,l0a_res_mv,l0a_res_rstd x4: 401/403/413, 24.5 to 30.9; 128x128 f32<-128x128 f32 x4
```

In both, POOL's spread and DVE's write start within 0.1 us of each other. With its source in SBUF one write takes 2.28 us and ends as the spread ends (28.62 us); with its source in PSUM it takes 0.40 beside the same spread. PE stands 2.92 us for it, and the first scores of l0x begin at 31.5 us (31.7 on core 6) against 27.7 and 29.1. The 3.6 us hold until the first projection of l2a (230.7 against 227.1 on core 1). By l3a they are gone (339.3 against 339.0): behind l2x's last scores the low clock lasts from about 285 to 293 us here, and in the changed kernel it comes twice between 282 and 300. That is so on all cores: from the last output of l1x to l3a they take 120.2 to 120.8 us here and 123.2 to 124.2 in the changed kernel. Why a start that is 3 us later has this effect stays open.

**The residual of l2a alone on DVE.**

```
+        if self.st.name != "l2a":
+            self.norm.dve_moments(dve, p, p + 1, total)
+            return
```

> The changed kernel with the residual of l2a alone added on VectorE as before; l0a and all else as changed. Theory R: 471.5 to 473, the start as changed, first scores of l2x within 1 us of where they stood relative to the first projection of l2a. Rival S, the loss was l2a's: 474 to 476 here.

Measured: 474.21 us, from 468.96 to 474.68 in 4 runs, ratio 0.9754 (0.9702 to 0.9805): Rival S's time, if it can be told, with Theory R's start. From the first projection of l2a to the first scores of l2x core 5 takes 25.0 us, where the changed kernel's core 1 takes 24.0: +1.0, of which 0.9 is PE's work, at a granted clock of 0.65 in place of 0.71. The end spreads over 6 us and doesn't settle more than that. Core 5 of its profile is of use for the tail of l2x:

```profile
283.15 0.66 PE L618 MATMUL bank<-w_ident,l2x_e 128*77 128x128 f32 x4 [2.89 <-ACT l2x_e L708]
...
277.20:283.10 5.90, 2.87 (x21) 2.30 (x19) 4.99 (x12) 5.32 (x23) 2.88 (x8) 1.00 0.89 362
283.10:292.10 9.00, 7.29 (x92) 4.57 (x92) 5.75 (x15) 5.96 (x14) 0.93 (x3) 1.00 0.23 96
```

The same idle of 2.89 us, the same list, and here the granted clock stays at 1.00 (2.4 GHz): the rest of the tail takes 9.0 us instead of 12.3. So 3.3 us of what the tail lost are the clock, and the idle time of 2.89 us alone does not bring the low clock about. Core 0 of the same execution has the same idle time, 2.88 us, and a granted clock of 0.80 over its tail.

## Why the prediction came out as it did, step by step

**The total.** Forecast −16 from the profiled 488.3; the profiled executions differ by 17.2, the two clean cores by 16.0. The offset of 2.9 us between a plain run and the profiled one was not there after the change (471.72 against 471.09), which is most of the distance from 475. Against the later runs of the kernel before the gain is 13 to 14, so the 16 was met on the clean cores and in the profiled pair, and is some 2 us too large for the whole kernel. That the sum came out so near is in part luck, two errors of opposite sign: on the clean cores the wide attentions and the factor stage gave more than their terms, and the end of l2x took 6 us for which there was no term.

**Start, 3 us: right on the cores it was read from, wrong in its middle step.** The first q moved from 17.2 to 14.7 on the cores of the pages, from 17.3 to 14.3 on the clean ones; both were among the latest of the eight before, and by the medians over all cores it moved by 1.6 us and the first scores of l0x by 2.0. The group of constant and rows landed at 10.71 (forecast 10), the first split ended at 7.87 (forecast 7.1). But the bias matmul came at 12.69, not 9.2. I had let the second queue leave SyncE's loads where they were, and l0a's weights landed some 3.5 us later. The load of `w_rows` was the seventh on the one queue, not the eighth, which changes nothing in the sum. The rule that I had weighed (the Trainium skill, Trainium Kernel Development and Optimization, Key Constraints: several issuers save issue time and share the engines) describes this: l0a's last weight took 7.4 us to land instead of 3.5. The 1.5 to 2 us that I took from it for the start are near the medians of 1.6 and 2.0, and the run with one queue shows that the second queue is needed for them: without it the scores of l0x begin no earlier than before.

**Wide attentions, 7 us: mechanism right, term too small on the clean cores.** PE's work fell by 9.1 us (forecast 8.7) and the stretches by 9.0; putting 8.0 us of work back made them 5.8 us longer at full clock. The lower bound of the term is −3.3 by its own numbers (12 against 8.7), not −4. On the slower four cores the stretches fell by 5.1 to 6.7, since l1x ran in part at a lower clock; the prediction had no term for that. DVE rose by 13.1 us in the two stretches, as forecast, though by 10.1 and 3.1 and not 8 and 5. The term of 1.7 us for new idle time is the one that was mis-sized: PE's idle time rose by 0.1, and its wait for the products is 0.5 us. The other lane covers nearly every quarter. Taking the wait away makes the stages 0.5 us shorter, the work and the wait 1.8 (62.0 to 61.0 and 58.9 to 58.1).

**Factor stage, 6 us: mechanism right; 7.6 measured, of which 5.1 are the stage's own code.** DVE's work fell from 62.91 to 54.58 us, 8.3 against a forecast of 9.3. One joined normalization (core 6) reads

```profile
414.08 0.41 DVE L2036 TENSOR_REDUCE l3x_tot<-l3x_qk 128x16 f32<-128x256 f32 x1
414.53 0.25 DVE L2038 RECIPROCAL l3x_tot<-l3x_tot 128x16 f32<-128x16 f32 x1
414.82 0.42 DVE L2040 TENSOR_TENSOR l3x_qk<-l3x_qk,l3x_tot 128x256 f32<-128x256 f32 x1
415.16 0.34 DVE L1643 SCALAR_TENSOR_TENSOR l3x_s<-bank,l3x_n_mv,l3x_w_l3x_wide 128x128 f32<-128x128 f32 x1
```

1.08 us from its start to the next instruction's, where the forecast had 1.05 in place of 1.50 [rows 7]. The stage became 7.6 us shorter on the clean cores. By the experiment 5.1 us of that are its code (6.6 or more on two cores), for 7.9 us less of DVE's work, so the share that reaches the end is 65%, near the forecast 60%. What the forecast lacked are the other 2.5 us, which neither the joined softmaxes nor the residuals explain. I had given the last part nothing; it fell from 38.90 to 34.90 us, while its granted clock rose from 0.68 to 0.76. That a matmul for an addition is an even trade does not hold either: the residuals take 3.1 us from DVE, and are worth 1.6 to 1.9 us.

**Residuals of l0a and l2a, 0: wrong for l0a, not settled for l2a.** I had traded a DVE instruction of 0.42 us for a matmul. In l0a it decides where the normalization reads from, and in the new lists this is worth 3.0 us at the first scores of l0x (medians of the cores, 28.3 and 31.3 us). The rows show the addition and its neighbours, but in the kernel before the spread did not stand beside the write, so no row could show the price. That what came back at the end was 0.9 us is the low clock's doing, as above. For l2a +1.0 us in its own stretch is measured, nearly all of it at a lower clock, and the whole time is too scattered to say more.

**The new lists: "a part of the range only".** This was the term that was missing. At the end of l2x they gather PE's idle time into one piece of 2.89 us (0.9 us more of it in all), and on all eight cores a stretch at 1.2 GHz follows. l2x's end, l2f and l3a's beginning gave back 6.0 us in all, most of it by the clock. The old order of the whole middle shortens the tail and spoils the way into l2a; the old order of the tail on three engines moves the wait to the fourth. What would repair it stays open, and none of the variants beats the changed kernel by more than the scatter while computing the same.

**The rivals.** Slower: PE's wait for the products is 0.5 us, not 1.09 an item; excluded. Weak: const did not land at 13 and the factor stage was of DVE's work, not of latency; excluded, though its attentions' 6 us are what the slower four cores have. More: on the clean cores it came near its bounds in the attentions (9.0 of 10) and in the factor stage (7.6 of 9.3), but not at the start, and the loss in l2x took the rest.

## What to carry to other kernels

Work moved from the full engine to one with room is worth nearly its full length where a second lane covers the new dependence; add idle time only where the other lane has nothing to run. When a kernel's instruction order is written anew, read the ends of the stages in both traces first, where the second lane runs out: the 4.6 us lost at one stage's end are more than half of what any part of the change gave. Moving the steps on three engines moved the wait to the fourth, so look at the lists of all that take part. And read stages on several cores: here half of the cores end 5 us behind the other half, and they set the time.

## What the runs showed of the hardware

A write by DVE of 128x128 float32 from SBUF to SBUF (0.33 us alone) took 2.28 us beside a product of POOL of 128x1232, and ended with it; the same write from PSUM took 0.40 beside the same product. The Trainium skill (SBUF — State Buffer, SBUF: two separate sides) says that GpSimd and a VectorE instruction that uses both ports or two SBUF inputs lock one shared pair of ports: whichever starts first has it for its whole instruction, and the other is blocked. The trace agrees, to 0.1 us: POOL's product started 0.07 us ahead. So an addition that goes to PE for other reasons can free a later instruction of DVE.

The granted clock after one and the same idle time of PE (2.89 us) was at 1.2 GHz for the most part of the next 12 us on core 1 of the changed kernel and at 2.4 on core 5 of the run with l2a's residual on DVE, 3.3 us of difference in a stage. In one and the same execution of the changed kernel l1x took 59.0 us on four cores and 61.2 to 62.8 on the other four. In this kernel time gained or lost early can vanish in such a stretch (3.6 us by l2a, 0.3 by l3a), so an early gain is read where it arises, and not from the end alone.
